# Source numbers of the node matches in PSUM as fp32, with the matches ahead of the gathered rows

**Trace summary.** How to read it: one execution, slowest core, us unless ns; L and a number is a source line. 1 busy time by engine, 2 the same in 40 slices (tenths; PEclk the granted TensorE clock), 3 DMA queues, 4 the chain that set the end, 5 groups by cost and what they waited for, 6 DMA issues and landing times.

```text
span 2386.0 us, 52335 instructions
## 1 busy us (share of the span) xinstructions
PE 2140.9 (90%) x14381; PEld 1316.7 (55%) x14381; DVE 1540.8 (65%) x3829; ACT 847.1 (36%) x1301; POOL 1649.7 (69%) x1701
## 2 busy tenths in 40 slices
PE   5698999999998999999999999999996799999996
PEld 5354555545454555555455544555553688888873
DVE  6665665656555656565565655565555688888886
ACT  5422222222222322222222222222222355555554
POOL 5777777777777777777777777777777455555543
PEclk8799999999999999999999999999998799999997
DMA  6454554554554555455455555455544677777741
GB/s 188 157 175 163 177 177 164 177 178 165 177 177 159 167 176 176 164 177 177 164 177 178 169 173 178 159 170 172 175 159 147 225 254 243 249 252 244 235 163 54
DMA packets 176231, 430.07 MB, mean 180 GB/s; under 512 B 36618, under 2 KB 64650, under 8 KB 176023
## 3 DMA queue, kind: packets, MB, share of 16 engines
q1 hardware_dynamic: 129496, 332.75, 40.1%
q0 software_dynamic: 46240, 94.69, 13.8%
q10 hardware_dynamic: 288, 0.26, 0.0%
HBM read 318.71 MB, written 108.86 MB: 179 GB/s over the span
## 4 chain that ended last, share of the span: by engine, by line
POOL 57%; issue 19%; PE 17%; DVE 2%; DMA 2%; ACT 2%; DVEq 1%; POOLq 0%; SPq 0%; ACTq 0%
POOL edge_buf L645 54%; PE ps L857 8%; PE ps L868 5%; POOL edge_buf L678 3%; PE ps L878 1%; DMA edge_buf<-p_table,src_idx 1%; PE ps L795 1%; PE ps L932 1%; PE ps L933 0%; PE ps L821 0%; DVE edge_buf L1100 0%; DVEq L1283 0%; DMA x_sb<-in_x 0%; PE ps L810 0%; ACT edge_buf L1085 0%
## 5 line engine op out<-in xcount | busy, mean ns | idle before, releaser
L645 POOL DMA_INDIRECT edge_buf<-p_table,src_idx x1445 | 1379.3, 955 | 450.5 <-issue 438.1
L821 PE MATMUL ps<-agg,x_sb 128*128 128x512 bf16 x2184 | 651.5, 380 | 0.0
L999 ACT ACTIVATE edge_buf<-ps,vecs 128x512 f32<-128x512 f32 x391 | 268.5, 687 | 1060.5 <-PE ps L795 1054.7
L1169 DVE TENSOR_TENSOR edge_buf<-edge_buf,ps 128x512 f32<-128x512 f32 x365 | 250.7, 687 | 509.2 <-ACT edge_buf L999 255.6
L821 PE MATMUL ps<-agg 128*128 128x512 bf16 x1638 | 542.5, 381 | 10.3 <-ACT edge_buf L999 9.8
L1176 DVE TENSOR_SCALAR agg<-agg,node_id 128x512 bf16<-128x512 int16 x1274 | 405.6, 374 | 15.4 <-PE ps L821 10.1
L795 PE MATMUL ps<-edge_buf,wT 128*128 128x512 f32 x730 | 412.5, 647 | 0.0
L678 POOL TENSOR_SCALAR edge_buf<-edge_buf,bn_k 128x1024 f32<-128x1024 f32 x196 | 233.9, 1194 | 215.8 <-PE ps L857 202.2
L810 PEld LDWEIGHTS ps<-ident,edge_buf 128*128 128x128 f32 x1445 | 174.7, 145 | 375.3 <-DMA edge_buf<-p_table,src_idx 263.8
L810 PE MATMUL ps<-ident,edge_buf 128*128 128x128 f32 x1445 | 232.4, 285 | 135.5 <-DMA edge_buf<-p_table,src_idx 134.6
L821 PEld LDWEIGHTS ps<-agg,x_sb 128*128 128x128 bf16 x2184 | 214.2, 98 | 194.6 <-issue 1.4
(11 more groups left out here) (114 smaller groups left out, 1374.2 us busy)
## 6 DMA issues: line engine op xcount, KB each, us to landing
edge_buf<-in_edge_attr SPq DMA_DIRECT2D x130, 768.0 KB
z_edges<-edge_buf SPq DMA_DIRECT2D x130, 768.0 KB
edge_buf<-z_edges SPq DMA_DIRECT2D x130, 768.0 KB, 4.2
win_rows<-p_table SPq DMA_DIRECT2D x1920, 0.5 KB
edge_buf<-p_table,src_idx POOLq DMA_INDIRECT x1445
agg<-in_src SPq DMA_DIRECT2D x26, 256.0 KB, 3.6
p_table<-x_sb SPq DMA_DIRECT2D x7, 448.0 KB, 2.7
agg<-inverse_counts SPq DMA_DIRECT2D x31, 101.0 KB, 5.3
```

The costliest lines, as they stand in the source:

```text
L645: pool.indirect_dma_start(out=g_buf[0:rows, r % U, k * C:(k + 1) * C], out_offset=None, in_=p_dram[:, :], in_offset=bass.IndirectOffsetOnA ...
L821: last = pe.matmul(pick_bank, part, node_hot[:, order % RING, :], start=(a == 0 and i == 0), stop=False)
L999: act.activation(z_buf[:, n % EB, 0:edges], bank[:, 0:edges], ACT.Identity, bias=vecs[:, 5:6]).then_inc(saved, 1)
L1169: dve.tensor_tensor(line, line, g_bank[r % 2][:, 0:edges], ALU.add).then_inc(z_saved, 1)
```

**Starting point.**

| what | value |
|---|---|
| time, median of 3 runs | 2383.99 us (2382.89 to 2384.43) |
| profiled execution, its own time | 2387.94 us |
| its span in the trace | 2386.0 us |
| TensorE matmul (PE) busy | 2140.9 us, 90% |
| VectorE (DVE) busy | 1540.8 us, 65% |
| ScalarE (ACT) busy | 847.1 us, 36% |
| GpSimd (POOL) busy | 1649.7 us, 69% |
| chain that ended last: GpSimd's gathers, L645 | 54% of the span |

**Task.**

```python
h = relu(layernorm(x))
e = concat([h[src], edge_attr], axis=1) @ w1.T + b1     # 200000 x 128
e = elu(batchnorm(e))                                   # statistics over all edges
agg = segment_sum(e, dst) / max(count(dst), 1)          # 6250 x 128
out = x + elu(batchnorm(concat([h, agg], axis=1) @ w2.T + b2))
```

**Modification.** The source numbers that the matches compare are written by ScalarE as fp32 into the eighth PSUM bank, a single copy, instead of as int16 into one of two buffers in SBUF. ScalarE's write for picked group j therefore waits until all matches of group j - 1 are made, instead of those of j - 2. In VectorE's program the matches for the next step stand ahead of the addition of the gathered rows, instead of behind it.

```diff
-        src_16 = agg[:, 0, src_from + GE:src_from + 2 * GE].bitcast(I16).rearrange("p (b e) -> p b e", e=GE)
-        assert src_from + 2 * GE <= TABLE
+        assert src_from + GE <= TABLE
...
+        src_bank = ps[:, 7, :]
...
             def spread_sources(j):

                 act.wait_ge(src_row_in, 16 * (j + 1))
-                wait(act, node_hot_ready, (j - 1) * NT)
-                act.activation(src_16[:, j % 2, :].rearrange("p (k g) -> p k g", k=K),
+                wait(act, node_hot_ready, j * NT)
+                act.activation(src_bank.rearrange("p (k g) -> p k g", k=K),
                                src_all.rearrange("p (g k) -> p k g", k=K), ACT.Copy).then_inc(src_ready, 1)
...
                 wait(dve, node_hot_used, order - RING + 1)
-                dve.tensor_scalar(node_hot[:, order % RING, :], src_16[:, j % 2, :], node_id[:, a:a + 1], None, ALU.is_equal).then_inc(node_hot_ready, 1)
+                dve.tensor_scalar(node_hot[:, order % RING, :], src_bank, node_id[:, a:a + 1], None, ALU.is_equal).then_inc(node_hot_ready, 1)
...
                 if n + 1 < GROUPS:
                     count_hot(n + 1)
+                for block_next in blocks_of(n + 1):
+                    match_nodes(*block_next)
                 if n > 0 and n - 1 not in PICKED:
                     add_gathered(n - 1)
-                for block_next in blocks_of(n + 1):
-                    match_nodes(*block_next)
                 if n > 0:
                     statistics(n - 1)
```

**Predicted.** The prediction took GpSimd's issue of indirect gathers to bound the stage up to about 1900 us, with VectorE's added match time absorbed by its idle time. The sum on the path setting the end was 0, giving 2385 us, range 2374 to 2412 us.

**After the run.** About level: a run takes 0.24% less time than it did.

| | before | after |
|---|---|---|
| time, median of 22 runs each on the same chips | 2385.65 us | 2380.26 us |
| ratio to before, 95% interval | | 0.9976 [0.9969, 0.9982] |
| profiled execution, its own time | 2387.94 us | 2377.89 us |
| its span in the trace | 2386.0 us | 2375.9 us |
| GpSimd's gathers, L645: busy | 1379.3 us | 1375.3 us |

The kernel became 0.24% faster. The forecast was no change at 2385 us, with a range that holds the result.

The account below looks back on a forecast made before the run.

Parts of the forecast that it names:

- GpSimd sets the pace: In the stage up to about 1900 us, GpSimd issues gathers at 1.25 us apiece, waiting only for issue; TensorE waits 215.7 us.
- The matches do not slow the gathers today, and PSUM has nothing to give back: In the gather stage, VectorE's matches leave the rate at 240 gathers per 300 us, so reading PSUM gains nothing there.
- The stretch at 130 to 165 us: Early in the stage, where matches only begin: 29 gathers in 35 us, taken as the same rate as later.
- A match will take 0.65 us: On VectorE, a 512-column match from PSUM takes 0.65 us against 374 ns, adding about 340 us over 1247 matches.
- The new order puts the matches into idle time: On VectorE, matches fill the 502.3 us idle ahead of additions of gathered rows; about 160 us idle is left.
- The strongest way to the other side, VectorE becomes the pace, 2425 us: If matches take about 0.8 us or waits use up VectorE's idle time, the stage grows some 40 us; slower: 0.28.
- ScalarE's spreading of the source numbers stays one operation per picked group: On ScalarE, writing the source numbers for the matches remains one operation for each picked group.
- A small gain if fewer gathers are stretched, hardly more than 10 us: In GpSimd's gathers, a possible gain of hardly more than 10 us; faster by over 0.2%: 0.17.

**Why the prediction was wrong.**

**The main cause.** The kernel became 0.24% faster, [0.18, 0.31], because GpSimd's gathers no longer collide with VectorE's matches. GpSimd issues 1445 gathers back to back and sets the pace of the first stage. Before, 46 gathers between 160 and 1830 us that began while VectorE ran an int16 match out of SBUF were stretched from 0.94 us to as much as 1.08 us, 3.8 us in all; with the sources in PSUM 658 began in a match and none was stretched. The last gather was issued 4.3 us earlier (1857.53 to 1853.19 us), and the medians of the times differ by 5.4 us. With PSUM as the source and the old order the ratio to before was 0.9979 [0.9969, 0.9989]; with the new order and the old int16 sources it was 1.0003 [0.9993, 1.0014]. With the same fp32 numbers and the new order, but in SBUF, the kernel took 2453.7 us: the gathers grew by 73 us. So the place of the source decides whether a match holds gathers. The order gave nothing by itself, and the type does not free them: in SBUF both types held gathers, int16 for 3.8 us in all and fp32 for 60.7 us. The int16 type in PSUM was not tried.

**Point by point.**

- "GpSimd sets the pace": right. Before and after it waits only for its own issue (but for 1.5 and 2.4 us of waits for TensorE between 300 and 1800 us), and TensorE waits for gathered rows (215.7 us before, 193.0 us after, between 300 and 1800 us).
- "The matches do not slow the gathers today, and PSUM has nothing to give back": this is the step that failed; the cost was 3.8 us and was put at 0. It was read from counts in windows, 240 gathers in 300 us, where one gather more or less is 0.4%. The stretch at 130 to 165 us, taken as one with hardly any matches, was no control either: 29 gathers in 35 us can't show a difference of 3%, and the other colliding operation, VectorE's comparison that builds the 0/1 matrix of the counts (L1208, two operands in SBUF), runs in it just the same. The sign stood in the gather's own line: a mean of 955 ns over a median of 944.
- "A match will take 0.65 us": it took 0.742 us, so the matches added 456 us (853.1 - 397.3) to VectorE instead of 340 us. Off in size, without consequence: VectorE's idle time ahead of the additions went from 502.3 to 50.7 us, and it kept up.
- "The new order puts the matches into idle time": so it did, but with PSUM as the source and the old order VectorE kept up as well, and the time was that of the whole change within the intervals.
- "The strongest way to the other side, VectorE becomes the pace, 2425 us": did not happen, even with a match of 0.742 us. The sum was off as well: at 0.8 us, 1247 matches add 531 us, 29 us more than the idle 502.3 us, and not 40.
- "ScalarE's spreading of the source numbers stays one operation per picked group": right in number, but with the single copy VectorE's matches waited 51.4 us for it between 150 and 1900 us, against 3.3 us before. That went into VectorE's slack.
- "A small gain if fewer gathers are stretched, hardly more than 10 us": this is what happened, but it was named as a side case instead of being looked up in single gathers.

**What the hold looks like.** In the trace before, 49 gathers that began in the comparison for the counts (two operands in SBUF, 0.35 us long) were stretched. For every one of them the time from the comparison's start to the gather's start plus the stretch comes to 0.21 to 0.24 us, whether it began 0.02 or 0.19 us in. With the fp32 sources in SBUF instead of PSUM, 65 stretched gathers began in single matches (0.49 us long), and for them the same sum is 0.34 to 0.38 us. The gather thus waits for a fixed point of VectorE's operation, some 0.13 us ahead of its recorded end in both, and does not run slowly beside it. The Trainium skill, page "SBUF — State Buffer", section "Who interferes with whom", says that VectorE and GpSimd share one pair of SBUF ports, held for a whole instruction, that `tensor_scalar` takes it in its two-port modes, and that `tensor_tensor` contends with GpSimd's reads when both inputs are in SBUF. The trace agrees on which operations hold a gather: the addition of gathered rows with one operand in PSUM (201 gathers began in it) and the statistics with one operand (181) stretched none. No run shows the ports themselves, and the gather is let go 0.13 us ahead of the operation's recorded end, not at it. By the same page of the Trainium skill, one input in PSUM should free the comparison for the counts, and with its column numbers in PSUM 1 of 126 gathers was stretched instead of 49 of 107. The Trainium skill, page "VectorE: DVE Perf Modes", section "Why PSUM operands drop a tier", says that a PSUM operand bars the mode that uses both SBUF read ports; the runs agree, as the same fp32 match took 742 ns from PSUM and 501 ns from SBUF.

**What stays open.** With PSUM as the source and the old order the last gather was issued 2.3 us earlier, while the interval of the time gives a gain of 2.6 to 7.4 us; with the column numbers of the counts' comparison in PSUM it was issued 5.6 us earlier, for a gain of 6.9 to 13.1 us. One trace each was seen, and from the last gather to the end the traces spread by 5.8 us (522.7 to 528.5 us), so what made up the rest is not shown. And fp32 sources in SBUF stretched 335 of 413 gathers that began in a match, where int16 sources stretched 46 of 259: with fp32 a gather is held from a longer part of the match (it was stretched when it began as late as 0.39 us in, against 0.20 us with int16), but why so many begin in that part is not shown.

**What to carry to other kernels.**

Where GpSimd's indirect gathers set the pace, an operation of VectorE that is idle-time work and off every chain can still cost time: what freed the gathers here was one operand in PSUM, even where that made the operation twice as slow, since VectorE kept up. Look for it in the gather's mean against its median and in the gathers that begin inside each VectorE operation, not in counts per window. In this kernel the comparison for the counts cost more than the matches did (6.5 against 3.8 us), and moving that one operand alone gave 0.42%.

**What the runs showed of the hardware that was not expected.**

A match out of fp32 SBUF, faster by a third than the one from PSUM (501 against 742 ns), made the kernel 73 us slower, and GpSimd's gathers grew by as much. An operation as short as 0.35 us on 128x192 elements holds a gather, in these traces by at most 0.22 us, and only a gather that begins in its first 0.2 us.
